# A cross-attention and quantised feed-forward layer on one core: from a looped program with a block-diagonal query tile to a straight program with 32-row score matmuls

## The edit

The whole kernel is written anew for the same result:

- There is no loop: each engine has a plain Python loop over `s` with every instruction written out. TensorE's order in a step s is one list (below); the stages now reach from batch s to batch s-6 there.
- The host hands in x also transposed (`xT`), the context only transposed (`ctxT`), the weights in tile order, and they are all loaded at the start. `transpose_x`, `xn` and the splits of x are gone: the mean is removed by centring the columns of Wq once (`column_means`, `centre_queries`), and the reciprocal deviation is multiplied into the query's table of cosines and sines (`tabs`, on POOL). Projections are plain float32 matmuls (3 for q and k, 1 for v, 2 for the output).
- The rotated q and k (128x512, dense) are turned by 4 transposes. ACT copies the high part (`split_high`), DVE subtracts for the low part (`split_low`), and SP writes both to a scratch in device memory, the high part twice (3 DMAs a batch), then reads them back so that the four slots of a head (high, high, low, pad) stand as 32 rows: 4 DMAs a batch into `q_stack` and `k_stack`. A group of four heads fills 128 rows, one head a quadrant of 32 rows. `q_diag` is gone.
- Scores are taken in 4 units a batch instead of 8 groups: 8 matmuls of 32 rows and 128 columns for `ps_max` and again 8 (float32r) for `ps_exp`, in pairs from two quadrants into two banks. DVE's max and ACT's exponential take 128x1024 at a time. Either tile is now one buffer of two banks: `need(pe, max_done, UNITS * b + u)` waits for the unit before.
- The values are written into `v_strip` by ACT straight from PSUM (3 copies), the clip of h moves from DVE to POOL, the division by the sums is one instruction, and the output is stored a batch at a time.

```diff
+            def store_q_hi(b):
+                r = b % 2
+                need(sp, hi_ready, b + 1)
+                if b >= 2:
+                    for h in range(2):
+                        sp.wait_ge(q_in[h][(b - 2) % STACKS], turn(b - 2, STACKS))
+                sp.dma_start(scr[r, 0, :, 0:2, :], bcast(T_hi[:, r, 0, :].bitcast(F32), 1, 2)).then_inc(q_hi_out[r], 16)
...
+            def store_k_hi(b):
...
+                sp.dma_start(scr[r, 1, :, 0:3:2, :], bcast(T_hi[:, r, 1, :].bitcast(F32), 1, 2)).then_inc(k_hi_out[r], 16)
...
+            def store_lo(b):
+                r = b % 2
...
+                sp.dma_start(lo_slots(r), T_lo[:, r, :, :].bitcast(F32)).then_inc(lo_out[r], 16)
...
+            def fetch(b, half, stacked, c, landed_in, hi_out):
...
+                sp.wait_ge(hi_out[r], turn(b, 2))
+                sp.wait_ge(lo_out[r], turn(b, 2))
+                need(sp, exp_scores, UNITS * (b - STACKS) + 2 * half + 2)
+                rows = scr[r, c].rearrange("(a q) s e -> (q s) a e", a=4)
+                dst = stacked[:, s, 4 * half:4 * half + 4, :].rearrange("p (a n) t -> p a (n t)", n=2)
+                sp.dma_start(dst.bitcast(F32), rows[:, 2 * half:2 * half + 2, :]).then_inc(landed_in[half][s], 16)
...
+            def place_maxima(b):
+                s = b % STACKS
+                need(sp, mxT_ready, b + 1)
+                sp.dma_start(q_stack[31::32, s, :, :].bitcast(F32), mxT[:, b % 2, :].bitcast(F32)).then_inc(max_in[s], 16)
...
+            for s in range(BATCH + 8):
+                at(s - 1, store_k_hi)
+                at(s - 1, store_lo)
+                at(s - 3, place_maxima)
+                at(s - 1, fetch_keys, 0)
+                at(s - 1, fetch_queries, 0)
+                at(s - 8, store)
+                at(s, store_q_hi)
+                at(s - 1, fetch_keys, 1)
+                at(s - 1, fetch_queries, 1)
...
+            def rotate(b):
...
+            def clip_h(b, half):
...
+            def split_high(b):
+                r = b % 2
+                need(act, rows_in_psum, b + 1)
+                need(act, q_hi_out[r], turn(b, 2) - 16)
+                need(act, k_hi_out[r], turn(b, 2) - 16)
+                act.copy(T_hi[:, r, :, :].rearrange("p c e -> p (c e)"), ps_misc[BANK["rows"]][:, :]).then_inc(hi_ready, 1)
+            def place_values(b):
...
+            def exponentials(b, u):
+                need(act, exp_scores, UNITS * b + u + 1)
+                need(act, av_done, 2 * (b - 2) + u // 2 + 1)
+                act.activation(expo[:, b % 2, u, :], ps_exp[:, :], ACT.Exp, scale=SCALE).then_inc(exp_done, 1)
...
+            def centre_queries():
+                dve.wait_ge(col_means, 1)
+                dve.tensor_tensor(wq[:, :, :], wq[:, :, :], bcast(ps_exp[:, 0:DIM], 1, DC), ALU.subtract)\
+                   .then_inc(wqc_ready, 1)
...
+            def split_low(b):
...
+            def maxima(b, u):
+                need(dve, max_scores, UNITS * b + u + 1)
+                need(dve, mx_in_psum, b - 1)
+                out = mx[:, b % 2, :].rearrange("p (j g) -> p j g", j=4)
+                dve.tensor_reduce(out=out[:, 2 * (u % 2):2 * (u % 2) + 2, 4 * (u // 2):4 * (u // 2) + 4],
+                                  in_=ps_max[:, :].rearrange("p (j g k) -> p j g k", j=2, g=4),
                                   axis=AX.X, op=ALU.max).then_inc(max_done, 1)
...
-                for n, (x_part, w_part) in enumerate(passes):
-                    if n == 2 * len(terms):
-                        st.wait(pe, lo_ready_sem, stage, 1, 1)
-                    ins = mm(out, x_part, w_part, n == 0, n == len(passes) - 1)
-                return ins
...
+            def project_qk(b):
+                ps = claim("qk", sin_done, 2 * b + 2)
+                landed(pe, xT_loaded, b)
...
+                mm(ps[:, DIM:2 * DIM], ctxT_all[:, b, :], wkv[:, 0:DIM])
...
+                for c in range(DC):
+                    ins = mm(ps[:, 0:DIM], xT_all[:, b, c, :], wq[:, c, :], c == 0, c == DC - 1)
+                ins.then_inc(qk_in_psum, 1)
...
+            def transpose_rows(b):
+                ps, r = claim("rows", lo_ready, b + 1), b % 2
+                need(pe, rot_ready, b + 1)
...
+                for t in range(4):
+                    ins = transpose(ps[:, 128 * t:128 * t + 128], rot[:, r, 128 * t:128 * t + 128], ident[:, :])
+                ins.then_inc(rows_in_psum, 1)
...
+            def scores_for_max(b, u):
...
+                    pe.wait_ge(q_in[u // 2][s], turn(b, STACKS))
+                    pe.wait_ge(k_in[u // 2][s], turn(b, STACKS))
+                need(pe, max_done, UNITS * b + u)
...
+                    g = 4 * (u // 2) + i
+                    for jj in range(2):
+                        j = 2 * (u % 2) + jj
+                        rows = slice(32 * j, 32 * j + 32)
+                        ins = mm(ps_max[:, 512 * jj + 128 * i:512 * jj + 128 * i + 128],
+                                 high_halves(q_stack[rows, s, g, :]), high_halves(k_stack[rows, s, g, :]))
                 ins.then_inc(max_scores, 1)
...
-            def scores_for_exp(st, g):
-                r = st.ring(S_ATT)
-                if g % 4 == 0:
-                    st.wait_dma(pe, neg_placed[g // 4], S_ATT, 16)
-                st.wait(pe, exp_done, S_ATT, GROUPS, g - 1)
-                mm(ps_exp[g % 2][:, :], k_stack[:, r, g, :], q_diag[:, r, g, :]).then_inc(exp_scores, 1)
...
+            def scores_for_exp(b, u):
+                s = b % STACKS
+                if u == 0:
+                    pe.wait_ge(max_in[s], turn(b, STACKS))
+                need(pe, exp_done, UNITS * b + u)
...
+                    g = 4 * (u // 2) + i
+                    for jj in range(2):
+                        j = 2 * (u % 2) + jj
+                        rows = slice(32 * j, 32 * j + 32)
+                        ins = mm(ps_exp[:, 512 * jj + 128 * i:512 * jj + 128 * i + 128],
+                                 k_stack[rows, s, g, :], q_stack[rows, s, g, :])
+                ins.then_inc(exp_scores, 1)
...
+            def weigh_values(b, half):
+                s = b % STRIPS
+                need(pe, exp_done, UNITS * b + 2 * half + 2)
+                if half == 0:
+                    need(pe, v_ready, b + 1)
+                    need(pe, av_copied, b)
+                for m in range(4 * half, 4 * half + 4):
+                    ps = ps_av[:, 128 * (m // 3):128 * (m // 3) + 128]
+                    for i in range(4):
+                        e = expo[:, b % 2, m // 2, 512 * (m % 2) + 128 * i:512 * (m % 2) + 128 * i + 128]
+                        ins = mm(ps[32 * i:32 * i + 32, :], v_strip[:, s, m, i, :], e, m % 3 == 0, m % 3 == 2 or m == 7)
                 ins.then_inc(av_done, 1)
...
+            for s in range(BATCH + 6):
+                at(s - 6, hidden, 0)
+                at(s - 5, project_out)
+                at(s - 4, scores_for_exp, 3)
+                at(s - 2, scores_for_max, 0)
+                at(s - 3, transpose_maxima)
+                at(s - 6, hidden, 1)
+                at(s, project_qk)
+                at(s - 4, weigh_values, 0)
+                if s == 2:
+                    transpose_weight_maxima()
+                at(s - 4, weigh_values, 1)
+                at(s - 2, scores_for_max, 1)
+                at(s - 3, scores_for_exp, 0)
+                at(s - 5, transpose_xq)
+                at(s - 4, transpose_av)
+                at(s - 3, project_v)
+                at(s - 2, scores_for_max, 2)
+                at(s - 3, scores_for_exp, 1)
+                at(s - 6, project_y)
+                at(s - 4, transpose_attn)
+                if s == 2:
+                    spread_weight_maxima()
+                at(s, transpose_rows)
+                at(s - 2, scores_for_max, 3)
+                at(s - 3, scores_for_exp, 2)
```

More of the change, by code:

```diff
@@ L16 @@
 HD = DIM // HEADS
-GROUPS = HEADS // 4
+UNITS = 4
 DC = DIM // 128
@@ L119, in bcast @@
+ATTN_HEAD = [STRIP_HEAD[3 * r + s][i] for s in range(3) for r in range(3) if 3 * r + s < 8 for i in range(4)]
+LOADS = ((0, 1), (1, 2), (2, 4), (4, 8), (8, 16))
+LATE = 6
+BANK = {"h0": 2, "wo": 1, "mx": 0, "h1": 1, "qk": 2, "xqT": 0, "av": 1, "v": 2, "y": 1, "attnT": 2, "rows": 0}
 def bcast(ap, axis, n):
@@ L1208 @@
     arrays, args = {}, []
[L1209 to L1211 removed]
+    for name, a in zip(_INS, _laid_out(inputs)):
         arrays[f"in_{name}_dram"] = a
```

1216 lines of the change are left out of this document (452 added, 764 removed).

## The program it belongs to

```python
q = (x @ Wq).reshape(b, n, N_HEADS, HEAD_DIM)          # x: layer-normed input
k, v = jnp.split(ctx @ Wkv, 2, axis=-1)
q = apply_axial_rope(q, pos_map)
k = apply_axial_rope(k, ctx_pos_map)
logits = jnp.einsum('bqhd,bkhd->bhqk', q, k) * scale
w = jax.nn.softmax(logits, axis=-1)
attn = jnp.einsum('bhqk,bkhd->bqhd', w, v)
x = x + attn.reshape(b, n, 256) @ Wout + bout
# feed-forward on layernorm(x): x, W1, W2 rounded to 4-bit levels, hidden values to 0..15
x = x + quant(relu(quant(norm(x)) @ W1q.T + b1q)) @ W2q.T + b2q
```

## Where the time went without the edit

| | |
|---|---|
| median of 3 runs | 283.37 us |
| profiled execution: first to last instruction | 282.8 us |
| PE busy | 238.8 us (84%) |
| DVE busy | 220.5 us (78%) |
| ACT busy | 196.5 us (69%) |
| POOL busy | 128.4 us (45%) |
| moved by DMA | 17.39 MB |

### One profiled run, no edit

One profiled execution on the slowest core, in us unless ns is written; L12 is line 12 of the kernel. 1 busy time (PEld: TensorE's weight loads), 2 busy tenths in 40 slices (PEclk: granted clock), 3 DMA queues, 4 the chain that ended last, 5 costly groups with the idle time before them and its releaser, 6 DMA issues.

```text
span 282.8 us, 8646 instructions
## 1 busy us (share of the span) xinstructions
PE 238.8 (84%) x2786; PEld 188.6 (67%) x2786; DVE 220.5 (78%) x569; ACT 196.5 (69%) x440; POOL 128.4 (45%) x265
## 2 busy tenths in 40 slices
PE   0045759699999999999999999999999999999563
PEld 0044648478787878787878777777787867666441
DVE  2979967779889888988898889888989788874431
ACT  3203426576796969696969696969696988878513
POOL 7726395335736353635363535354545370420010
PEclk9997697999999999999999999999999999999755
DMA  7931212621212131213121312131212111200101
GB/s 181 328 116 35 50 37 49 188 52 41 48 42 51 41 86 41 51 41 85 38 48 38 85 38 48 38 85 38 48 38 78 41 41 42 76 3 5 37 0 37
DMA packets 31786, 17.39 MB, mean 61 GB/s; under 512 B 6545, under 2 KB 31377, under 8 KB 31761
## 3 DMA queue, kind: packets, MB, share of 16 engines
q1 hardware_dynamic: 29696, 17.06, 24.1%
q10 hardware_dynamic: 2064, 0.02, 0.4%
HBM read 6.31 MB, written 2.10 MB: 30 GB/s over the span
## 4 chain that ended last, share of the span: by engine, by line
PE 64%; DVE 12%; issue 10%; POOL 6%; ACT 6%; DMA 2%; ACTq 0%; DVEq 0%; POOLq 0%
PE ps_misc L962 36%; PE ps_av L962 10%; PE ps_max L962 10%; PE ps_exp L962 8%; DVE red L681 2%; ACT h_i L622 2%; DMA q_diag<-mxT 2%; DVE xT_lo L770 2%; POOL v_strip L490 1%; DVE xn L858 1%; ACT xT_hi L557 1%; ACT xqT L611 1%; ACT q_rows L568 1%; DVE by_sin L792 1%; DVE by_cos L787 1%
## 5 line engine op out<-in xcount | busy, mean ns | idle before, releaser
L801 DVE TENSOR_REDUCE mx<-ps_max 128x4 f32<-128x512 f32 x128 | 86.5, 684 | 22.7 <-PE ps_max L962 21.2
L593 ACT ACTIVATE expo<-ps_exp 128x512 f32<-128x512 f32 x128 | 78.7, 617 | 16.4 <-PE ps_exp L962 15.2
L962 PE MATMUL ps_exp<-q_diag,k_stack 128*128 128x512 f32 x128 | 59.6, 468 | 1.8 <-DMA q_diag<-mxT 1.8
L962 PE MATMUL ps_max<-k_stack,q_diag 96*128 96x128 bf16 (+1 forms) x512 | 52.6, 225 | 1.8 <-DVE mx L801 1.5
L622 ACT ACTIVATE h_i<-ps_misc,b1q,relu_scale 128x128 int16<-128x128 f32 x128 | 49.2, 497 | 2.5 <-PE ps_misc L962 2.5
L962 PEld LDWEIGHTS ps_max<-k_stack,q_diag 96*128 96x128 bf16 (+1 forms) x512 | 35.0, 99 | 17.0 <-issue 13.7
L962 PE MATMUL ps_av<-expo,v_strip 128*32 128x128 f32 x1024 | 41.0, 279 | 0.0
L490 POOL TENSOR_TENSOR v_strip<-v_comp,zeros 128x32 f32<-128x32 f32 x128 | 28.2, 260 | 23.5 <-PE ps_av L962 23.5
L962 PEld LDWEIGHTS ps_av<-expo,v_strip 128*32 128x32 f32 x1024 | 24.1, 109 | 9.4 <-issue 3.3
L473 POOL TENSOR_TENSOR q_rows<-rot,q_rows 128x256 f32<-128x256 f32 x16 | 12.1, 753 | 38.8 <-ACT q_rows L568 38.8
L962 PEld LDWEIGHTS ps_exp<-q_diag,k_stack 128*128 128x128 f32 x128 | 24.4, 191 | 2.6 <-DMA q_diag<-mxT 2.0
(11 more groups left out here) (123 smaller groups left out, 502.4 us busy)
## 6 DMA issues: line engine op xcount, KB each, us to landing
q_diag<-q_comp SPq DMA_DIRECT2D x128, 64.0 KB, 2.1
w<-in_L_ffn_W_dram SPq DMA_DIRECT2D x2, 1024.0 KB, 8.3
out_dram<-y SPq DMA_DIRECT2D x8, 256.0 KB, 2.2
c_in<-in_ctx_dram SPq DMA_DIRECT2D x16, 64.0 KB, 2.0
x_all<-in_x_dram SPq DMA_DIRECT2D x1, 1024.0 KB, 6.0
x_all<-in_x_dram SPq DMA_DIRECT2D x1, 512.0 KB, 6.0
q_diag<-mxT SPq DMA_DIRECT2D x32, 8.0 KB, 1.8
x_all<-in_x_dram SPq DMA_DIRECT2D x2, 128.0 KB, 2.6
```

The source lines that it names most:

```text
L593: act.activation(expo[:, g % EXPO, :], ps_exp[g % 2][:, :], ACT.Exp, scale=SCALE).then_inc(exp_done, 1)
L801: dve.tensor_reduce(out=mx[:, r, 4 * g:4 * g + 4], in_=ps_max[g % 2][:, :].rearrange("p (h k) -> p h k", h=4), axis=AX.X, op=ALU.max).then ...
L962: return pe.matmul(out, lhsT, rhs, start=start, stop=stop, skip_group_check=True, **kw)
```

## On the chip

The edit saved 5.7% of the run time.

| | before | after |
|---|---|---|
| median | 284.38 us (283.13 to 285.52, 4 runs) | 268.02 us (266.66 to 268.96, 4 runs) |
| ratio, 95% interval | | 0.9429 (0.9375 to 0.9483) |
| profiled execution, first to last instruction | 282.8 us | 266.4 us |
| moved by the large DMA queue | 17.06 MB | 40.52 MB |

The change takes 5.7% off the kernel's time. The forecast was 254 us with a range of 236 to 285. The measured time lies in the range, but outside the 246 to 262 that the forecast's own case was given, and the reason is not one of those that the rivals named.

A forecast was written before the change was run, and what follows sets the result against it. The prediction took TensorE to bound the kernel before and after: 5.52 + 2.76 + 0.9 + 2.72 = 11.9, plus 0.3 not busy, a 12.2 us step; 33.3 + 18.1 x 12.2 = 254 us, range 236 to 285.

The forecast's parts named there:

- the forecast's own case: Whole kernel: TensorE stays the bound at 12.2 us a step, 254 us, within 246 to 262; chance 0.45.
- values: TensorE's matmuls weighing the values, unchanged by the change: 2.28 us a step.
- scores, 4 times a unit of each kind: TensorE's score matmuls for maximum and exponential, with pairs on different quadrants overlapping: 2.72 us a step.
- the rest, with projections and changes of shape: TensorE's hidden, `project_y` and transposes 3.24, plain float32 projections 2.76, changes of shape 0.9 us a step.
- not busy: TensorE's idle time in a full step, kept at 0.3 us from 0.32 before.
- changes of shape: TensorE switching between 32-row, 32-column and whole-array work: nine a step at 0.10 us each, 0.9 us.
- Rivals 1 and 2: TensorE's scores: float32r pairs do not overlap, 287 us (0.20); neither kind does, or float32r costs like float32, 300 us (0.12).
- rival 4: TensorE: everything overlaps and changes of shape cost nothing; step 11.0, then DVE is next, 236 us; chance 0.08.
- The detour: Rotated rows through device memory: 7.2 us of DMA in a 12.2 us step, hidden if the waits allow.
- My condition: Sign in the profile after: TensorE's last wait is never for the fetched rows (`q_in`) or the placed maxima (`max_in`).
- From step to time: Whole kernel: 33.3 us before first scores, then 3.5 filling, ten full and 4.6 draining steps of 12.2 us.
- rival 3: Maxima or second halves come late by DMA, 1 us of wait each step: step 13.2, 272 us; chance 0.15.

The follow-up runs named there:

- the last version: Kernel after, with the clip of h on VectorE, the rotation issued ahead of GpSimd's two additions and four output buffers `y` in place of two: 246.81 us.
- the first experiment: Kernel after, with only the clip of h moved back from GpSimd to VectorE: 251.70 us.

## Afterwards

### Why the prediction was right, and where it was not

**The step.** Forecast 12.2, measured 12.70, or 12.55 undisturbed. The closeness is an accident: the first is the length of TensorE's list, the second that of a loop through GpSimd, with 1.6 us of waits in TensorE.

**TensorE's list** can be checked in the last version, where it alone fills the step from 106.96 to 117.84, 10.88 us:

| term | forecast | measured |
|---|---|---|
| values | 2.28 | 1.89 |
| scores, 4 times a unit of each kind | 2.72 | 2.50 |
| the rest, with projections and changes of shape | 3.24 + 2.76 + 0.9 = 6.90 | 1.03 + 1.74 + 1.47 + 2.15 = 6.39 |
| not busy | 0.3 | 0.10 |
| sum | 12.2 | 10.88 |

Each row of the table was somewhat high, 1.3 us in all. Within the third row the projections were not: a record came every 0.24 to 0.25 us (0.23 forecast), some 2.95 us for the twelve where 2.76 was forecast. What was too dear were the changes of shape: 6.39 - 2.95 is 3.44, only 0.2 over the 3.24 of the rest, where 0.9 was set for nine changes. The scores came out near the forecast for another reason: not both kinds at half price, but the float32r unit at 0.59 (0.44 forecast) with the bf16 unit nearly free beside it (0.24 forecast). Rivals 1 and 2, in which pairs do not overlap, are refuted: their 3.5 and 1.9 us for the two kinds together are 5.4 against 2.5. That includes the reading by the Trainium skill's LDWEIGHTS rule (TensorE: Matmul & The Clock Gate), under which 32 loads one after another would by estimate take 3.4 us; the four units took 2.4 to 2.5, so these loads do not run one after another. By its work for TensorE the change is close to rival 4 (11.0), which I had given 0.08.

**The step that failed: GpSimd.** The prediction had: "two clips, each between DVE's 0.28 and the 1.29 of a 512-wide addition: 4.5 to 6.5. The bound stays with TensorE." Two things are wrong in it. First, the upper end: an addition with two inputs is no upper bound for a clip with one. It took 1.92 us; POOL was busy 8.1 us a step. The Trainium skill (GPSIMD Engine Reference, 4.1 Engine selection) calls GpSimd roughly at line rate for one input; for this instruction, int16 in and bf16 out with two operations, the measurement is 1.92 us against VectorE's 0.28, nearly seven times as long, and it decides. Second, and more important, the argument was made with sums: 8.1 of 12.6 us would not be a bound either. With both clips at the forecast's own 1.29 us the loop would have been 12.55 - 2 x 0.63 = 11.3 us (an estimate), still above TensorE's 10.9. The first failure was of a size, the second of method. The rotation, from which the next batch's rows, scores and stores come, stands at the end of POOL's list, behind work that waits for TensorE's `hidden` of the same step; I followed such a loop for SP and for the maxima, and not for POOL. The experiment that only changes the order, at the same busy time, gives 1.0 us of the step back.

**VectorE and ScalarE.** The reduce at 1.214 us (1.21 forecast) and the exponential at 1.030 (1.0 to 1.23) are right. VectorE was busy 10.3 us a step, not 9.7, ScalarE 8.9, within 8 to 9 (the terms that the prediction names for it add up to 8.7 to 9.7).

**The detour** through device memory is hidden in full steps, as forecast. The stores landed in 3.2 to 4.2 us and the fetches in 2.9 to 3.1 rather than 2.2, and `q_stack<-mxT` was TensorE's last wait in three of the nine steps, 2.5 us in all. My condition "`q_in` and `max_in` never the last wait of TensorE" was met only nearly. It cost no time: the step from 120.53 to 133.09, with 0.54 us of this wait, is as long as its neighbours, in which the wait for `xq` stands in its place.

**From step to time.** By marks in TensorE's list (the first `weigh_values` of steps 6 and 16 start at 83.81 and 208.40; the list reaches them 1.4 us into the step), the 12.3 us by which the forecast was short lie here:

| | forecast | measured | |
|---|---|---|---|
| until step 6's values | 33.3 + 3.5 x 12.2 + 1.4 = 77.4 | 83.8 | +6.4 |
| ten steps | 122.0 | 124.6 | +2.6 |
| the rest | 4.6 x 12.2 - 1.4 = 54.7 | 58.0 | +3.3 |

The first line is the largest. Some 2.7 us of it are there when the first unit of scores is done (36.04 for 33.3; it started at 35.5, within 31 to 39 but above the value taken), and 3.6 come in the four steps of filling (46.3 us for 3.5 x 12.2 = 42.7). There TensorE had a granted clock of 0.74 against 0.91 in the earlier trace rows: it idles more and works at the lower level for part of the time. In the last line the clips are part of the last batches' path, as the first experiment showed.

**The loop.** "Changes nothing in the full steps: the 0.32 not busy is all it could give" is right in its bound and wrong in its first half: the full steps became 0.27 us shorter, 0.15 of it time in which TensorE was not busy and 0.12 busy time.

**The chances.** Faster was right, at 0.78. But the time lies where rival 3 (272) was, with 0.15, and came by a mechanism that had no chance of its own. The range held the time because it reached to the rivals, not because they were the right ones.

### What to carry to other kernels

When work is moved to an engine with time to spare, bound its price from the same operation with the same types, and then follow that engine's list once around the step: what stands behind the moved work, who waits for it, and whether that waiter's result comes back to the head of the list. A loop of that kind sets the step at half load, and a change of order alone, with no faster instruction, gave back 1.0 us of 12.7 here. In the profile it shows as an engine with a large share of the chain that ended last and a middling busy share: here 27% and 50%.

### What was not expected of the hardware

- A two-operation clip of 128x512 from int16 to bf16 took 1.92 us on GpSimd and 0.28 us on VectorE.
- The same clip on VectorE took 0.27 us alone and up to 1.37 us when it started inside an addition of two SBUF tiles on GpSimd: unless it got in first, it ended 0.14 to 0.16 us after the addition, however early it had started.
- 16 matmuls of 32 rows and 128 columns, eight bf16 and eight float32r, took 0.62 us back to back, and the eight float32r ones alone 0.59 us, or 0.60 with consecutive ones in one quadrant.
- Writing the hardware loop of the kernel before out took 0.27 us off each full step of 14.30 us.
- In the filling of the kernel after, the granted clock was 0.72 to 0.74, and in the kernel with the clip done twice it was 0.56 to 0.58 for the 4 us behind a wait of TensorE of 0.9 us.
